# An eight-core Macaron layer: the split of z ahead of the gates, GpSimd held behind it, a reordered front, an earlier last load and a plain fp32 pair in the second stage

## The chip, the cores and the metric

One Trainium2 chip, all eight cores. Each core computes one sequence of the batch with its own copy of the weights; the cores do not speak to each other. The time is that of the slowest core, in device microseconds. Shown are three runs of the kernel before, 83.32, 83.98 and 84.17 us, and one profiled execution.

## The reference, cut to what matters

```python
x = x + 0.5 * ffn(layernorm(x))        # first stage of the kernel (k = 0)
x = x + retrieval(layernorm(x))        # between the stages
x = x + 0.5 * ffn(layernorm(x))        # second stage (k = 1), the same weights

def ffn(x):
    q, k, v = x @ Wq + bq, x @ Wk + bk, x @ Wv + bv
    a = softmax(q k^T / sqrt(128)) v @ Wo + bo
    z = x + a
    gates = softmax(z @ Wg + bg)                       # 8 experts
    h = relu(z @ W1[e] + b1[e])                        # 128 -> 512, every expert
    return z + sum_e gates[e] * (h @ W2[e] + b2[e])    # 512 -> 128
```

All in float32. One core has 256 tokens of 128 features. Every token goes through all 8 experts.

## The kernel before

Tokens lie in two tiles of 128. Most matrices are held transposed, features on partitions, so `z` is one tile of 128 x 256. An expert's 512 hidden features are four blocks of 128; two blocks are a **pair**, so there are 16 pairs in a stage (`NPAIR`), two for each expert. The products of a pair with W1 are its `up`, those with W2 its `down`. TensorE runs `up` of pair p and then `down` of pair p - 4 (`LAG`), so that four banks of PSUM are in flight.

Matmuls in plain fp32 are costly, so most pairs are split: a value is taken as a high part in fp32r (`whi`, `zhi`, `hhi`) and the rest (`wlo`, `zlo`, `hlo`), and three fp32r products (`up_high` L349 has two, `up_low` L362 the third) stand for one fp32 product. The first four pairs of stage 1 (`WHOLE_UP`) and the last pair of each stage are done whole, in plain fp32 (`up_whole` L332), the first of them by token tile, so that it starts when the first tile of z is there. In stage 2 the first two pairs are split; `up_high` for their first blocks runs ahead of the logits.

Who does what, each in the order of its own queue:

- SP issues the loads: x, the attention weights, experts 0 to 6 (`LOADS_FIRST` = 7). Then it waits for `gT` (the transposed gates), writes them to DRAM, reads them back spread over all partitions in two halves (`gbc`, L265), and only then loads expert 7 and the shapes for the retrieval (L268, L269).
- ScalarE casts the weights of experts 2 to 7 to `whi`, half an expert at a time (`cast_w_hi` L498, places in `CASTS_FIRST` and `CASTS_AT`), does `relu` for every pair, `hi` for most split pairs, the exponents, and the copy of `gT` (`GATES_EVAC_AT`, behind pair 2).
- VectorE computes z, its split (`split_z` L664, behind `gate_shift` L688), the residual, the gates (`gate_sum`, `gate_norm`), `lo` of every split pair and the gated sums. At the first sixteen-element steps of the gates it reads the logits from PSUM (`lg`) and then works between tiles in SBUF (`lsh`, `gts`).
- GpSimd makes `wlo` from `wraw` and `whi` (`split_w_lo` L844), half an expert at a time, as soon as ScalarE's cast is there. For experts 0 and 1 it issues casting loads instead (`cast_w_hi` L840), behind the arrival of expert 7.
- TensorE starts with 15 products of zeros (`WARM`) and has such fills at other places (`FILL`). It transposes x, computes `wvo` (Wv times Wo, L470 to L473) and then begins the attention: transposes of the normalised rows, two fills, queries and keys, scores, and so on. At pair 3 of stage 1 it transposes the gates (`gates_T` L420), which needs `gts`.

A bank of `up` comes free when `lo` (or, for whole pairs, `relu`) of the pair four before is done. VectorE's first gated product waits in its queue behind `lo` of pair 8.

Of the kernel before, what the change touches and what calls it, by code (L numbers as in the profile page):

```python
# [13 lines left out]
P = 128  # L14
# [17 lines left out]
FILL = {"xT": 0, "uT": 14, "q": 2, "probs": 8, "context": 2, "up": 4, "retrieval": 2}  # L32
# [13 lines left out]
GATES_EVAC_AT = (2, 2)  # L46
# [4 lines left out]
WHOLE_UP = 4  # L51
MODE = ((WHOLE,) * WHOLE_UP + (IN_BANK,) * (NPAIR - 1 - WHOLE_UP) + (WHOLE,),
# [9 lines left out]
CASTS_FIRST = ((2, 0), (2, 1))  # L62
# [3 lines left out]
LOADS_FIRST = 7  # L66
DPOW_AT = 11


def macaron(nc, x, experts, attn_weights, params, identity, decay_shapes, out, gate_rows):  # L70
    ctx = ExitStack()
    with ctx:
# [179 lines left out]
        @block.sync  # L252
        def _(sp):
            sp.dma_start(xs[:, :, :], x).then_inc(x_in, 16)
            sp.dma_start(wattn[:, :], attn_weights).then_inc(wattn_in, 16)
            for e in range(LOADS_FIRST):
                sp.dma_start(wraw[:, e, :, :], experts[:, e, :, :]).then_inc(w_in[e], 16)
            for k in range(PHASES):

                sp.wait_ge(gT_done, k + 1)  # L260
                sp.dma_start(gate_rows[k], gT[:, :]).then_inc(gate_rows_out, 16)
                sp.wait_ge(gate_rows_out, 16 * (k + 1))
                for i in range(GATE_HALVES):
                    es = slice(i * NE // GATE_HALVES, (i + 1) * NE // GATE_HALVES)
                    sp.dma_start(gbc[:, es, :], gate_rows[k, es, :].partition_broadcast(P)).then_inc(gbc_in[i], 16)  # L265
                if k == 0:
                    for e in range(LOADS_FIRST, NE):
                        sp.dma_start(wraw[:, e, :, :], experts[:, e, :, :]).then_inc(w_in[e], 16)  # L268
                    sp.dma_start(shp[:, :, :, :], decay_shapes).then_inc(shapes_in, 16)  # L269

            sp.wait_ge(x_done, TL)
            sp.dma_start(out, xs[:, :, :]).then_inc(stored, 16)
            sp.wait_ge(stored, 16)

        @block.tensor
        def _(pe):
# [5 lines left out]
            def attention(k):  # L282
# [6 lines left out]
                fill(FILL["q"])  # L289
# [39 lines left out]
                if k:  # L329
                    fill(FILL["up"])  # L330

# [17 lines left out]
            def up_high(k, p, i):  # L349

                e, d = p // PPE, (p % PPE) * PAIR + i
                if k == 0 and d == 0:
                    pe.wait_ge(w1hi_done[e], 1)
                if d == 0 and (k == 0 or e in DMA_CASTS):
# [15 lines left out]
            def up(k, p):  # L370
                if k == 0 and p < WHOLE_UP:
                    up_whole(k, p)
                    return
                if k == 0 and p == WHOLE_UP:
                    pe.wait_ge(zlo_done, 1)
                for i in range(PAIR):
                    if k == 0 or p >= PPE or i > 0:
                        up_high(k, p, i)
                    up_low(k, p, i)
# [90 lines left out]
            pe.wait_ge(wattn_in, 16)  # L470
            pe.matmul(up_ps[1][:, 0:P], wvT, wo, start=True, stop=True)
            pe.wait_ge(params_in, 16)
            pe.matmul(up_ps[1][:, P:P + 1], wo, pcol[:, COL_BV:COL_BV + 1], start=True, stop=True).then_inc(wvo_ready, 1)  # L473
            for k in range(PHASES):
                attention(k)

                if k:
                    pe.wait_ge(zhi_done, 1 + TL)
                    for p in range(PPE):
                        up_high(k, p, 0)  # L480
                    logits(k)
                    pe.wait_ge(zlo_done, k + 1)
                for p in range(NPAIR + LAG):
                    if p < NPAIR:
                        up(k, p)
                    if k == 0 and p == 0:
                        logits(k)
                    if p == GATES_T_AT[k]:
                        gates_T(k)
                    if p >= LAG:  # L490
                        down(k, p - LAG)
                fold(k)
                if k == 0:
                    retrieval()

        @block.scalar
        def _(act):
# [67 lines left out]
            for k in range(PHASES):  # L565
                attention(k)
                if k == 0:
                    for e, n in CASTS_FIRST:
                        cast_w_hi(e, n)
                for p in range(NPAIR):  # L570
                    relu(k, p)
                    if p == 0:
                        gate_exp(k)
# [26 lines left out]
        def _(dve):  # L600
# [23 lines left out]
            def attention(k):  # L624
# [25 lines left out]
                for i in range(TL):  # L650
                    dve.wait_ge(a_ready, TL * k + i + 1)
                    if i == 0:
                        dve.wait_ge(ub_done, k + 1)
                    if k == 0:
                        dve.tensor_tensor(zF[:, tile(i)], context_ps[i], ub[:, tile(i)], ALU.add).then_inc(z_done, 1)
                    else:
                        dve.tensor_tensor(zhi[:, tile(i)], context_ps[i], ub[:, tile(i)], ALU.add).then_inc(zhi_done, 1)
                if k:
                    for i in range(TL):
                        dve.tensor_tensor(zF[:, tile(i)], context_ps[i], ub[:, tile(i)], ALU.add).then_inc(z_done, 1)  # L660
                    dve.wait_ge(z_done, TL * (k + 1))
                    dve.tensor_tensor(zlo[:, :], zF[:, :], zhi[:, :].bitcast(F32), ALU.subtract).then_inc(zlo_done, 1)

            def split_z():  # L664
                dve.wait_ge(z_done, TL)
                dve.tensor_copy(zhi[:, :], zF[:, :]).then_inc(zhi_done, 1)
                dve.wait_ge(zhi_done, 1)
                dve.tensor_tensor(zlo[:, :], zF[:, :], zhi[:, :].bitcast(F32), ALU.subtract).then_inc(zlo_done, 1)  # L668

            def residual():  # L670
                dve.wait_ge(x2T_done, 1)
                dve.tensor_tensor(facc[:, :], zF[:, :], x2T[:, :], ALU.add).then_inc(facc_set, 1)  # L672

# [116 lines left out]
            for t in range(TL):  # L790
# [9 lines left out]
            dve.tensor_tensor(qk_scale[:, :], pcol[:, COL_QS:COL_QS + 1], pcol[:, COL_KS:COL_KS + 1], ALU.mult  # L800
                              ).then_inc(qk_scale_done, 1)
            dve.wait_ge(log_one_done, 1)
            dve.wait_ge(low_logit_done, 1)
            dve.tensor_tensor(log_decay, low_logit, log_one, ALU.subtract).then_inc(log_decay_done, 1)
            for k in range(PHASES):
                if k:
                    normalise(2)
                    attention(1)
                gate_shift(k)
                if k == 0:  # L810
                    split_z()
                    residual()
                for p in range(NPAIR):
                    if p == 0:
# [9 lines left out]
                    if p == 0:  # L824
# [9 lines left out]
        def _(pool):  # L834
# [28 lines left out]
            for e in range(len(DMA_CASTS), LOADS_FIRST):  # L863
# [4 lines left out]
            for e in range(LOADS_FIRST, NE):  # L868
# [54 lines left out]
```

## Time and profile before

| | us |
|---|---|
| median of three runs (range) | 83.98 (83.32 to 84.17) |
| profiled execution | 84.45 |
| its span on the slowest core, core 5 | 82.7 |
| spans of the eight cores | 79.3 to 82.7 |

| engine, core 5 | busy us | share of the span |
|---|---|---|
| TensorE | 75.4 | 91% |
| VectorE | 55.2 | 67% |
| ScalarE | 52.7 | 64% |
| GpSimd | 25.5 | 31% |

The span runs from the first to the last instruction of a core. A busy share is an average over stages with different limits: the chain of waits and the timeline of one stage tell which engine ends last there. Time stamps are microseconds from the start of the span. In a timeline, `x2` behind a row means two instructions merged, and what stands in brackets is the idle time before the row and what ended it. A plain fp32 matmul shows as two records.

### The profile page before, as it was taken

To read this page: it belongs to the slowest core of one execution; us is meant where nothing else is said; L and a number is where in the kernel's file an instruction comes from. 1 tells how busy PE (TensorE), PEld (TensorE's weight loads), DVE (VectorE), ACT (ScalarE), POOL (GpSimd) and SP (SyncE) were. 2 spreads that over 40 slices of the span, in tenths; PEclk is the share of its full clock that TensorE was granted. 3 is DMA by queue.
4 is the path that set the end of the run, shared out by engine and by line. 5 is a ranking of instruction groups with operands and counts; after the bars stand their busy time and mean duration, and the time that the engine had idled before them with its cause. 6 is when DMAs were issued, how large, how long until landed. Compare 5 with 4: busy or idle time off the path is not lost.

```text
span 82.7 us, 1580 instructions; the slowest of 8 cores (79.3 to 82.7 us)
## 1 busy us (share of the span) xinstructions
PE 75.4 (91%) x549; PEld 71.2 (86%) x549; DVE 55.2 (67%) x148; ACT 52.7 (64%) x131; POOL 25.5 (31%) x30
## 2 busy tenths in 40 slices
PE   4999999906999999999999969999999999999980
PEld 4998979605899999999998949899999999999950
DVE  1446734992088658797979836653858589999960
ACT  2435636964996999999306034714999999998000
POOL 1051003992999619499903120000000000000000
PEclk9999999999579999999999999999999999999999
DMA  1979999820099974910000000000003910000001
GB/s 11 269 180 198 311 319 327 317 81 8 4 61 198 394 298 83 392 48 0 0 0 0 0 0 0 0 8 0 0 4 131 319 65 0 0 0 0 4 0 63
DMA packets 2919, 8.46 MB, mean 102 GB/s; under 512 B 464, under 2 KB 864, under 8 KB 2912
## 3 DMA queue, kind: packets, MB, share of 16 engines
q1 hardware_dynamic: 2336, 7.23, 30.2%
q0 software_dynamic: 288, 1.05, 4.0%
q10 hardware_dynamic: 288, 0.09, 0.4%
q8 instruction: 4, 0.07, 0.3%
q14 instruction: 3, 0.02, 0.1%
HBM read 8.22 MB, written 0.15 MB: 101 GB/s over the span
## 4 chain that ended last, share of the span: by engine, by line
PE 79%; DVE 11%; issue 4%; POOLq 1%; POOL 1%; ACT 1%
PE up_ps L359 9%; PE up_ps L365 8%; PE up_ps L360 8%; PE down_ps L395 8%; PE down_ps L407 8%; PE down_ps L408 7%; PE down_ps L411 7%; PE up_ps L280 7%; PE down_ps L305 2%; DVE facc L672 2%; DVE zlo L668 2%; PE down_ps L318 1%; PE up_ps L346 1%; PE down_ps L326 1%; PE up_ps L326 1%
## 5 line engine op out<-in xcount | busy, mean ns | idle before, releaser
L851 POOL TENSOR_TENSOR wlo<-wraw,whi 128x512 fp32r<-128x512 f32 (+1 forms) x16 | 20.0, 1279 | 9.7 <-ACT whi L501 8.6
L544 ACT ACTIVATE hF<-up_ps,pcol 128x256 f32<-128x256 f32 x42 | 17.1, 469 | 2.8 <-PE up_ps L365 2.8
L359 PE MATMUL up_ps<-zhi,wlo 128*128 128x256 f32 x56 | 17.0, 305 | 0.0
L360 PE MATMUL up_ps<-zhi,whi 128*128 128x256 f32 x56 | 15.9, 285 | 0.0
L365 PE MATMUL up_ps<-zlo,whi 128*128 128x256 f32 x56 | 15.8, 286 | 0.0
L407 PE MATMUL down_ps<-hhi,wlo 128*128 128x256 f32 x52 | 14.7, 283 | 0.0
L408 PE MATMUL down_ps<-hhi,whi 128*128 128x256 f32 x52 | 14.6, 281 | 0.0
L411 PE MATMUL down_ps<-hlo,whi 128*128 128x256 f32 x52 | 14.6, 280 | 0.0
L280 PE MATMUL up_ps<-zeros 128*128 128x256 f32 x59 | 11.3, 336 | 1.2 <-DVE zeros L788 1.2
L686 DVE TENSOR_TENSOR hlo<-hF,hhi 128x512 fp32r<-128x512 f32 x15 | 10.3, 689 | 3.0 <-ACT hhi L551 2.6
L359 PEld LDWEIGHTS up_ps<-zhi,wlo 128*128 128x128 f32 x56 | 10.8, 193 | 0.4
L360 PEld LDWEIGHTS up_ps<-zhi,whi 128*128 128x128 f32 x56 | 10.8, 193 | 0.2
L365 PEld LDWEIGHTS up_ps<-zlo,whi 128*128 128x128 f32 x56 | 10.7, 193 | 0.0
L280 PEld LDWEIGHTS up_ps<-zeros 128*128 128x128 f32 x59 | 9.3, 230 | 1.2 <-DVE zeros L788 1.2
L407 PEld LDWEIGHTS down_ps<-hhi,wlo 128*128 128x128 f32 x52 | 9.8, 188 | 0.0
L408 PEld LDWEIGHTS down_ps<-hhi,whi 128*128 128x128 f32 x52 | 9.8, 188 | 0.0
L411 PEld LDWEIGHTS down_ps<-hlo,whi 128*128 128x128 f32 x52 | 9.8, 188 | 0.0
L686 DVE TENSOR_TENSOR hlo<-up_ps,hhi 128x512 fp32r<-128x512 f32 x11 | 7.6, 688 | 3.1 <-ACT hhi L551 2.2
L544 ACT ACTIVATE up_ps<-up_ps,pcol 128x256 f32<-128x256 f32 x22 | 8.9, 442 | 0.8 <-PE up_ps L365 0.7
L501 ACT CAST whi<-wraw 128x512 fp32r<-128x512 f32 (+1 forms) x12 | 6.9, 594 | 1.5 <-DMA wraw<-experts 1.5
L395 PE MATMUL down_ps<-hF,wraw 128*128 128x256 f32 x24 | 7.2, 432 | 0.0
L551 ACT CAST hhi<-hF 128x512 fp32r<-128x512 f32 x11 | 6.8, 622 | 0.3
(133 smaller groups left out, 117.5 us busy)
## 6 DMA issues: line engine op xcount, KB each, us to landing
wraw<-experts SPq DMA_DIRECT2D x8, 512.0 KB, 10.8
gbc<-gate_rows SPq DMA_DIRECT2D x4, 512.0 KB, 5.5
whi<-experts POOLq DMA_DIRECT2D x2, 512.0 KB, 4.6
shp<-decay_shapes SPq DMA_DIRECT2D x1, 384.0 KB, 8.5
wattn<-attn_weights SPq DMA_DIRECT2D x1, 260.0 KB, 3.0
xs<-x_rows SPq DMA_DIRECT2D x1, 128.0 KB, 2.5
out_rows<-xs SPq DMA_DIRECT2D x1, 128.0 KB, 1.7
ident_t<-identity ACTq DMA_DIRECT2D x1, 64.0 KB, 2.7
```

What stands on the lines that cost most here:

```text
L280: pe.matmul(up_ps[2][:, 0:SEQ], zeros[:, 0:P], zeros[:, :], start=True, stop=True)
L359: pe.matmul(dst, w1lo[:, e, tile(d)], zhi[:, :], start=True, stop=False)
L360: pe.matmul(dst, w1hi[:, e, tile(d)], zhi[:, :], start=False, stop=False)
L365: last = pe.matmul(pair_bank(k, p)[:, i * SEQ:(i + 1) * SEQ], w1hi[:, e, tile(d)], zlo[:, :], start=False, stop=True)
L395: last = pe.matmul(dst, wraw[:, e, 1, tile(d)], kept(k, p)[:, i * SEQ:(i + 1) * SEQ], start=(d == 0), stop=(d == DQ - 1))
L407: pe.matmul(dst, w2lo[:, e, tile(d)], hhi[:, slot(k, p), cols], start=(d == 0), stop=False)
L408: pe.matmul(dst, w2hi[:, e, tile(d)], hhi[:, slot(k, p), cols], start=False, stop=False)
L411: last = pe.matmul(dst, w2hi[:, e, tile(d)], hlo[:, slot(k, p), cols], start=False, stop=(d == DQ - 1))
L501: act.copy(whi[:, e, n, cols], wraw[:, e, n, cols]).then_inc((w1hi_done, w2hi_done)[n][e], 1)
L544: act.activation(h, up, ACT.Relu, bias=pcol[:, COL_B1 + n:COL_B1 + n + 1]).then_inc(relu_done, 1)
L686: dve.tensor_tensor(hlo[:, slot(k, p), :], h, hhi[:, slot(k, p), :].bitcast(F32), ALU.subtract).then_inc(lo_done, 1)
L851: pool.tensor_tensor(wlo[:, e, n, cols], wraw[:, e, n, cols], whi[:, e, n, cols].bitcast(F32), ALU.subtract).then_inc((w1lo_done, w2lo_don ...
```

## The change

What it does, part by part:

- `split_z` runs in both stages directly behind z and ahead of the gates. In stage 1 the gates are finished (`gate_sum`, `gate_norm`) before the residual, and the two small scales of the retrieval (`qk_scale`, `log_decay`) come behind that.
- GpSimd waits for `zlo` before it splits the first weights.
- ScalarE casts only the first half of expert 2 ahead of pair 0 and the second half behind it, ahead of the gates' exponent; `gT` is copied behind pair 3 instead of pair 2.
- TensorE: `wvo` is computed behind the first transposes of the attention, in place of two fills; two fills stand where it was.
- SP issues expert 7 with the other loads, ahead of the gate rows.
- Stage 2: its first pair is done whole, in plain fp32 by token tile, followed by the logits; the fills ahead of it and the early `up_high` are gone.

```diff
-FILL = {"xT": 0, "uT": 14, "q": 2, "probs": 8, "context": 2, "up": 4, "retrieval": 2}
+FILL = {"xT": 2, "uT": 14, "q": 2, "probs": 8, "context": 2, "retrieval": 2}
-GATES_EVAC_AT = (2, 2)
+GATES_EVAC_AT = (3, 2)
+WHOLE_UPS = (WHOLE_UP, 1)
-CASTS_FIRST = ((2, 0), (2, 1))
+CASTS_FIRST = (2, 0)
+CAST_AHEAD_OF_GATES = (2, 1)
-LOADS_FIRST = 7
+CASTS_AHEAD_OF = 7
...
-            for e in range(LOADS_FIRST):
+            for e in range(NE):
                 sp.dma_start(wraw[:, e, :, :], experts[:, e, :, :]).then_inc(w_in[e], 16)
...
-                    for e in range(LOADS_FIRST, NE):
-                        sp.dma_start(wraw[:, e, :, :], experts[:, e, :, :]).then_inc(w_in[e], 16)
...
-                fill(FILL["q"])
+                if k == 0:
+                    pe.wait_ge(wattn_in, 16)
+                    pe.matmul(up_ps[1][:, 0:P], wvT, wo, start=True, stop=True)
+                    pe.wait_ge(params_in, 16)
+                    pe.matmul(up_ps[1][:, P:P + 1], wo, pcol[:, COL_BV:COL_BV + 1], start=True, stop=True
+                              ).then_inc(wvo_ready, 1)
+                else:
+                    fill(FILL["q"])
...
-                if k:
-                    fill(FILL["up"])
...
-                if k == 0 and p < WHOLE_UP:
+                if p < WHOLE_UPS[k]:
                     up_whole(k, p)
                     return
-                if k == 0 and p == WHOLE_UP:
-                    pe.wait_ge(zlo_done, 1)
+                if p == WHOLE_UPS[k]:
+                    pe.wait_ge(zlo_done, k + 1)
                 for i in range(PAIR):
-                    if k == 0 or p >= PPE or i > 0:
-                        up_high(k, p, i)
+                    up_high(k, p, i)
                     up_low(k, p, i)
...
-                if k:
-                    pe.wait_ge(zhi_done, 1 + TL)
-                    for p in range(PPE):
-                        up_high(k, p, 0)
-                    logits(k)
-                    pe.wait_ge(zlo_done, k + 1)
-                for p in range(NPAIR + LAG):
+                up(k, 0)
+                logits(k)
+                for p in range(1, NPAIR + LAG):
...
                 if k == 0:
-                    for e, n in CASTS_FIRST:
-                        cast_w_hi(e, n)
+                    cast_w_hi(*CASTS_FIRST)
                 for p in range(NPAIR):
                     relu(k, p)
+                    if k == 0 and p == 0:
+                        cast_w_hi(*CAST_AHEAD_OF_GATES)
                     if p == 0:
                         gate_exp(k)
...
-                    if k == 0:
-                        dve.tensor_tensor(zF[:, tile(i)], context_ps[i], ub[:, tile(i)], ALU.add).then_inc(z_done, 1)
-                    else:
-                        dve.tensor_tensor(zhi[:, tile(i)], context_ps[i], ub[:, tile(i)], ALU.add).then_inc(zhi_done, 1)
-                if k:
-                    for i in range(TL):
-                        dve.tensor_tensor(zF[:, tile(i)], context_ps[i], ub[:, tile(i)], ALU.add).then_inc(z_done, 1)
-                    dve.wait_ge(z_done, TL * (k + 1))
-                    dve.tensor_tensor(zlo[:, :], zF[:, :], zhi[:, :].bitcast(F32), ALU.subtract).then_inc(zlo_done, 1)
+                    dve.tensor_tensor(zF[:, tile(i)], context_ps[i], ub[:, tile(i)], ALU.add).then_inc(z_done, 1)
...
             attention(0)
-            dve.tensor_tensor(qk_scale[:, :], pcol[:, COL_QS:COL_QS + 1], pcol[:, COL_KS:COL_KS + 1], ALU.mult
-                              ).then_inc(qk_scale_done, 1)
-            dve.wait_ge(log_one_done, 1)
-            dve.wait_ge(low_logit_done, 1)
-            dve.tensor_tensor(log_decay, low_logit, log_one, ALU.subtract).then_inc(log_decay_done, 1)
+            split_z(0)
             for k in range(PHASES):
                 if k:
                     normalise(2)
                     attention(1)
+                    split_z(1)
                 gate_shift(k)
                 if k == 0:
-                    split_z()
+                    gate_sum(k)
+                    gate_norm(k)
                     residual()
+                    retrieval_scales()
                 for p in range(NPAIR):
-                    if p == 0:
+                    if k and p == 0:
                         gate_sum(k)
...
-                    if p == 0:
+                    if k and p == 0:
                         gate_norm(k)
...
+            pool.wait_ge(zlo_done, 1)
-            for e in range(len(DMA_CASTS), LOADS_FIRST):
+            for e in range(len(DMA_CASTS), CASTS_AHEAD_OF):
                 split_w_lo(e)
```

`retrieval_scales` holds the lines for `qk_scale` and `log_decay` that are taken out above.

## Rows read from the trace of the kernel before

**Rows 1.** Spans and mean granted TensorE clock of three cores.

```profile
core 0: 80.8 us, clock 1.000
...
core 4: 79.6 us, clock 1.000
core 5: 82.7 us, clock 0.979
```

**Rows 2.** Waits, core 5: engine, line, awaited: us in total, times, longest.

```profile
PE down_ps L423 <- DVE gts L707: 2.8, 1, 2.8
```

**Rows 3.** Chain that ended last, core 5, 12 to 28 us: start, us, what.

```profile
12.30 1.13 PE up_ps L346 x8
13.43 0.36 PE down_ps L417 x4
...
14.23 0.80 DVE lsh L696
...
18.37 0.85 DVE gts L707
...
19.65 0.19 PE up_ps L359
...
24.48 0.12 PE up_ps L359
...
26.05 0.12 PE up_ps L359
```

**Rows 4.** Timeline of GpSimd, core 5: start, us, what, idle before.

```profile
13.73 5.46 POOL L851 TENSOR_TENSOR wlo<-wraw,whi 128x512 fp32r<-128x512 f32 x4 [7.13 <-ACT whi L501]
```

**Rows 5.** Stretch, length, busy by engine, granted clock, DMA share, GB/s, core 5.

```profile
20.00:24.00 4.00, 4.00 (x17) 3.53 (x16) 0.93 (x2) 4.00 (x11) 3.35 (x3) 0.57 0.44 23
```

**Rows 6.** Timeline of ScalarE, core 5.

```profile
13.03 1.14 ACT L501 CAST whi<-wraw 128x512 fp32r<-128x512 f32 x2 [1.50 <-DMA wraw<-experts]
...
15.19 0.60 ACT L501 CAST whi<-wraw 128x512 fp32r<-128x512 f32 x1
...
19.69 0.36 ACT L559 COPY gT<-down_ps 8x256 f32<-8x256 f32 x1 [1.91 <-PE down_ps L423]
19.96 1.13 ACT L501 CAST whi<-wraw 128x512 fp32r<-128x512 f32 x2
```

**Rows 7.** Timelines of ScalarE (first row) and VectorE, core 4.

```profile
18.23 1.13 ACT L501 CAST whi<-wraw 128x512 fp32r<-128x512 f32 x2
...
14.20 1.14 DVE L696 TENSOR_TENSOR lsh<-lg,nlmx 128x16 f32<-128x16 f32 x1
...
27.58 0.48 DVE L716 SCALAR_TENSOR_TENSOR down_ps<-down_ps,pcol,gbc 128x256 f32<-128x256 f32 x1
...
30.65 0.69 DVE L686 TENSOR_TENSOR hlo<-up_ps,hhi 128x512 fp32r<-128x512 f32 x1 [0.67 <-ACT hhi L551]
...
38.77 0.61 DVE L741 SCALAR_TENSOR_TENSOR end_gated<-down_ps,pcol,gbc 128x128 f32<-128x128 f32 x2
```

**Rows 8.** Timeline of VectorE, core 5: the end of stage 1.

```profile
41.98 0.61 DVE L741 SCALAR_TENSOR_TENSOR end_gated<-down_ps,pcol,gbc 128x128 f32<-128x128 f32 x2 [0.20 <-PE down_ps L395]
```

**Rows 9.** Timeline of VectorE, core 5: z's first tile in both stages.

```profile
11.87 0.29 DVE L655 TENSOR_TENSOR zF<-up_ps,ub 128x128 f32<-128x128 f32 x1 [1.24 <-PE up_ps L326]
...
54.38 0.29 DVE L657 TENSOR_TENSOR zhi<-up_ps,ub 128x128 fp32r<-128x128 f32 x1 [1.22 <-PE up_ps L326]
```

**Rows 10.** DMA issues of `gbc` in stage 1, core 5.

```profile
DMA to landing us min/median/max: 6.4/6.8/7.3
```

**Rows 11.** Timeline of core 0: `wvo`, the scores, z's first tile.

```profile
5.47 0.80 PE L471 MATMUL up_ps<-wattn 128*128 128x128 f32 x2 [0.30 <-DMA wattn<-attn_weights]
...
9.05 1.77 PE L305 MATMUL down_ps<-kT,qT 128*128 128x128 f32 x8
...
13.68 0.29 DVE L655 TENSOR_TENSOR zF<-up_ps,ub 128x128 f32<-128x128 f32 x1 [1.21 <-PE up_ps L326]
```

**Rows 12.** Chain that ended last, core 5, 54.5 to 57.5 us.

```profile
57.34 0.12 PE up_ps L359
```

More of the change, by code:

```diff
@@ L353, in up_high @@
                     pe.wait_ge(w1hi_done[e], 1)
-                if d == 0 and (k == 0 or e in DMA_CASTS):
+                if d == 0 or p == WHOLE_UPS[k]:
                     pe.wait_ge(w1lo_done[e], 1)
@@ L468, in _ @@
             fill(FILL["xT"])
[L470 to L473, printed above, removed]
             for k in range(PHASES):
                 attention(k)
-                if k:
-                    pe.wait_ge(zhi_done, 1 + TL)
-                    for p in range(PPE):
-                        up_high(k, p, 0)
-                    logits(k)
-                    pe.wait_ge(zlo_done, k + 1)
-                for p in range(NPAIR + LAG):
+                up(k, 0)
+                logits(k)
+                for p in range(1, NPAIR + LAG):
                     if p < NPAIR:
                         up(k, p)
-                    if k == 0 and p == 0:
-                        logits(k)
                     if p == GATES_T_AT[k]:
@@ L653, in attention, with split_z @@
                         dve.wait_ge(ub_done, k + 1)
-                    if k == 0:
-                        dve.tensor_tensor(zF[:, tile(i)], context_ps[i], ub[:, tile(i)], ALU.add).then_inc(z_done, 1)
-                    else:
-                        dve.tensor_tensor(zhi[:, tile(i)], context_ps[i], ub[:, tile(i)], ALU.add).then_inc(zhi_done, 1)
-                if k:
-                    for i in range(TL):
-                        dve.tensor_tensor(zF[:, tile(i)], context_ps[i], ub[:, tile(i)], ALU.add).then_inc(z_done, 1)
-                    dve.wait_ge(z_done, TL * (k + 1))
-                    dve.tensor_tensor(zlo[:, :], zF[:, :], zhi[:, :].bitcast(F32), ALU.subtract).then_inc(zlo_done, 1)
-            def split_z():
-                dve.wait_ge(z_done, TL)
+                    dve.tensor_tensor(zF[:, tile(i)], context_ps[i], ub[:, tile(i)], ALU.add).then_inc(z_done, 1)
+            def split_z(k):
+                dve.wait_ge(z_done, TL * (k + 1))
                 dve.tensor_copy(zhi[:, :], zF[:, :]).then_inc(zhi_done, 1)
-                dve.wait_ge(zhi_done, 1)
+                dve.wait_ge(zhi_done, k + 1)
                 dve.tensor_tensor(zlo[:, :], zF[:, :], zhi[:, :].bitcast(F32), ALU.subtract).then_inc(zlo_done, 1)
@@ L672, in residual, with retrieval_scales @@
                 dve.tensor_tensor(facc[:, :], zF[:, :], x2T[:, :], ALU.add).then_inc(facc_set, 1)
+            def retrieval_scales():
+                dve.tensor_tensor(qk_scale[:, :], pcol[:, COL_QS:COL_QS + 1], pcol[:, COL_KS:COL_KS + 1], ALU.mult
+                                  ).then_inc(qk_scale_done, 1)
+                dve.wait_ge(log_one_done, 1)
+                dve.wait_ge(low_logit_done, 1)
+                dve.tensor_tensor(log_decay, low_logit, log_one, ALU.subtract).then_inc(log_decay_done, 1)
             def hi(k, p):
@@ L867, in _ @@
                 cast_w_hi(e)
-            for e in range(LOADS_FIRST, NE):
+            for e in range(CASTS_AHEAD_OF, NE):
                 split_w_lo(e)
```

## The prediction

> **What bounds the kernel now.** I read the spans of the cores first [rows 1]: core 5 ends last at 82.7 us, core 4 needs 79.6. So the time is that of the worst of eight cores, and a change pays by what it takes from the worst. Then the waits [rows 2]: TensorE stood 2.8 us once, for `gts` on VectorE. The chain of waits [rows 3] shows why: after the logits it runs over VectorE, where operations of two SBUF inputs last several times their work. `lsh` and `gts` took 0.80 and 0.85 us for 16 elements a row. GpSimd was splitting weights beside them, four halves in 5.46 us, 1.37 each [rows 4], and each stalled operation ended about where one of these halves ended. Behind the stall TensorE's granted clock was 0.57 from 20 to 24 us, that is mostly the lower level, 1.2 GHz [rows 5].
>
> The stall is not the whole price. ScalarE has its own queue: on core 5 it stood before the `gT` copy and began the casts of expert 4 at 19.96 [rows 6]; on core 4 it began them at 18.23 and ran without a gap until the stage ended at 38.77 [rows 7], 20.54 us later. The other cores with an early expert 7 agree within 0.1. On core 5 the same stretch took 22.02, up to 41.98 [rows 8], as its slower TensorE kept ScalarE waiting. From the end of stage 1 to the end of the span it is 40.83 us on core 4 (79.6 less 38.77) and 40.7 on core 5. I therefore count in ScalarE's time: it is next in line once TensorE's stall is gone.
>
> **The change, part by part.**
>
> Stage 1, the split of z ahead of the gates, GpSimd behind it. z's second tile is done on core 5 0.75 us after the first began (11.87 [rows 9], 0.46 between them, 0.29 each); `zhi` 0.28 and `zlo` 0.42 (their lengths in the timeline without GpSimd beside them) put `zlo` at about 13.4. GpSimd cannot begin before the first cast of expert 2 is done, 13.03 plus 0.6 [rows 6], so its new wait costs nothing here; queued behind it are only weight splits. On a core with an earlier expert (core 4, cast at 12.1) it starts 0.4 later than now; its next deadline is the fifth pair on TensorE at 16.7, 2 us after. Then `lsh` asks at 14.0 and still waits for the first half's end at 14.9, to finish at 15.03 as now. The second cast now comes behind the first relu pair (13.55 plus 0.72), ends at 14.8, and the second half can't start before it. `gate_exp` and the cast of (3,0) therefore stay at 15.07 and 15.19. On core 4, where `lsh` today sits through both halves (1.14 us [rows 7]), it gets in between: its chain of ScalarE moves 0.75 earlier.
>
> `gts` now asks at 15.7 instead of 18.37, waits for the second half and is there at about 16.4; TensorE comes to the transposes at 16.3 to 16.48. The stall of 2.8 goes, with it the low clock, under which two pairs took 4.83 us (19.65 to 24.48) against 1.57 for the one behind (to 26.05 [rows 3]): TensorE's own path shortens by 2.8 plus 1.7.
>
> ScalarE: the second relu pair, the cast of (3,1) and the third pair keep their times behind 15.19. It was free at 17.78 then (19.69 less 1.91 idle); work that waits in its queue starts 0.12 ahead of the end before it, so the casts of expert 4 begin at 17.66, where they stood at 19.96 [rows 6]. The `gT` copy (0.27 in the queue, 19.69 to 19.96) moves behind them and the fourth pair. So the end of stage 1 is 17.66 + 20.54 + 0.27 = 38.47, against 41.98: **3.51 us less**. TensorE alone would reach it by about 37.9 (gates at 16.4 for 0.25, four pairs of 1.57, eight of twelve products of 0.117, then three downs of half that and one of 0.86), so ScalarE binds. This work hides: the residual, `qk_scale` and `log_decay` on VectorE, which move behind the gates, each behind one half of GpSimd: 17.9, 19.1, 20.4, and the next work of VectorE is the fifth pair's relu at 20.9; the splits for experts 4 to 6 (done by 26.6, each 1.5 ahead of its pair); expert 7's load, which now lands behind expert 6 at about 19 instead of 30.5.
>
> SP's queue: the eighth load is issued behind the seventh, at 6.2 us; nothing waits on SP until `gT`. Gate rows: `gT` starts at 19.4 (0.3 earlier), their first half is issued at 21.2 and may take 6.4 [rows 10], landing at 27.6. VectorE wants it where core 4 did, 9.35 behind the casts of expert 4 (27.58 less 18.23 [rows 7]), at 27.3; it has 0.67 idle two pairs on [rows 7], so up to 0.7 late costs nothing. Without the expert's 512 KB behind it the half should come sooner.
>
> Front: the two products for `wvo` leave the queue ahead of the transposes (0.65 us); two fills (0.43) stand there, and the products replace two fills behind. On core 5 that is 0.1 to 0.2, and hidden, as ScalarE waits for expert 2. On core 0 it matters: `wvo` stood 0.3 for its weights, up to 5.47, with the transposes behind it; the score products still took 1.77 us there where core 5 needs 1.19 for the same eight, and z came at 13.68, against 11.87 on core 5 [rows 9, 11]. Behind the transposes the products come at about 6.0, with the loads in, and nothing stands idle. I take core 0 to come near the others: stage 1 ends at 38.4 there too. Bounds: nothing, and its ScalarE keeps its times, or all of 1.6.
>
> Stage 2, its first pair as plain fp32 by token tile: it was four products ahead of the logits, and eight behind. In stage 1 this form takes 1.13 us for the pair and 0.36 for the logits [rows 3]; started 0.43 behind z's first tile, as there (12.30 less 11.87 [rows 9]), that is 54.38 + 0.43 + 1.49 = 56.30, just where the logits end now. z's halves are ready at 55.9. Behind it stand six products of 0.117 instead of the present 1.04 us up to the third pair at 57.34 [rows 12]: **0.34 less**. The four fills removed lay in TensorE's idle time. Bounds: 0, if VectorE binds the tail, to 0.34; I take 0.34, since relu of the first pair starts 0.9 earlier.
>
> Sum: core 5: 82.7 - 3.51 - 0.34 = 78.85; cores 0 to 7 by the same sum 78.4 to 78.9. Around the span lie 84.45 - 82.7 = 1.75, which gives 80.6; I forecast **80.7** for the worst of eight. The profiled execution is 0.47 above the median of 83.98; the cores that stalled made it so, and I don't subtract that.
>
> The Trainium skill (SBUF — State Buffer, "SBUF: two separate sides") calls the port pair of VectorE and GpSimd an exclusive lock: an operation of VectorE with two SBUF inputs is shut out for a whole instruction of GpSimd, and the other way round. The trace agrees [rows 3, 4]: 16 elements cost 0.80. By that rule the three operations moved behind the gates each pay up to 1.37 us where now two of them run ahead of it, which speaks against this change; that is rival D.
>
> **The rivals.**
>
> B, the front does not heal on every core (0.18). One core keeps core 0's slow products up to the scores; its z comes at about 13.0, GpSimd is held until 14.5, `lsh` is through at 15.8, and everything comes 0.85 later: 80.7 + 0.9 = 81.6. For it: core 0 today. Against: cores with the same wait for weights got over it by themselves.
>
> C, the eighth load takes bandwidth from expert 2 (0.08). If it were shared fully, 512 KB at 320 GB/s are 1.6 us on a landing at 12.9; the cast heads ScalarE's queue, and the chain behind it slides by 1.4: 82.1. Against: the loads are issued in turn and land in turn. [...]
>
> D, VectorE arrives late with its moved work (0.05). If each of the three misses a gap once more, three more halves, it is free at 24 instead of 20.4, and the banks of pairs 5 to 7 come late; ScalarE has caught up but for 0.5: 81.2.
>
> E, `lsh` misses the gap on the slowest core (0.06), because the second cast is ready before the first half ends: plus one half, 1.3: 82.0. Core 4 shows it today.
>
> F, slower than before (0.04): the gate rows. VectorE stands at the first gate with the low halves of later pairs queued behind it, whose banks TensorE needs. Past 27.9 every microsecond of lateness is one of the time. It decides from a landing 10.8 us after the issue: 27.9 + 4.1 less 21.2, the 4.1 being what lies between 80.7 and 84.8, 1% above the median. With 11.5 the time is 80.7 + 4.8 = 85.5. The longest landing of such a half is 7.3 [rows 10]. GpSimd's two casting loads now start at 26.6, beside it, instead of 30.7.
>
> **How the numbers follow.** The forecast has 0.57; 0.02 is for the change gaining nothing measurable. A measurement tells about 1% from no change, 0.84 us, as the runs lie 0.85 apart. B to E all end below 83.1: faster 0.94, same 0.02, slower 0.04. The range goes from 79.8 (the half-microsecond between the profiled execution and the median, and a front that gains) to 82.2, above C and E.
>
> **What would show it.** `gts` done by 16.5 and no wait of TensorE for it above 0.3; granted clock 1.00 on all cores at 20 us; casts of expert 4 at 17.4 to 17.7; ScalarE without gaps from there and the last gated sum at 38.2 to 38.6; no core above 79.2; the third pair of stage 2 2.6 us behind z's first tile instead of 2.96; z on every core by 12.3. I am wrong if TensorE or VectorE, not ScalarE, sets the end of stage 1, if a core's z comes at 13, or if VectorE waits at the first gate.

## The result, and the profile after

The changed kernel takes 81.12 us (median of 4 runs, 80.82 to 81.40) where the kernel before took 83.97 in the same comparison: a ratio of 0.9673, with a 95% interval of 0.9608 to 0.9737. The forecast was 80.7, the range 79.8 to 82.2; the measured 81.12 lies in it. The profiled execution took 80.98 us, its slowest core 79.2. All eight cores lie within 0.7 us, where they were 3.4 apart, and the granted clock is near 1.00 on all of them [rows 1]. In some executions, of any kernel, the cores of a whole die run at a lower clock; the medians and ranges below hold them, the ratios leave them out, and the other executions are called undisturbed. Three cores of the view of spans:

```profile
core 0: 78.9 us, clock 0.997
...
core 3: 79.2 us, clock 1.000
...
core 5: 79.1 us, clock 1.000
```

TensorE's wait for `gts`, 2.8 us in [rows 2], is gone on core 5; the waits of TensorE on core 3, the slowest, show what is left of it:

```profile
PE down_ps L415 <- DVE hlo L680: 0.5, 2, 0.3
PE down_ps L427 <- DVE gts L701: 0.2, 1, 0.2
```

With it went the low clock: 20 to 24 us on core 5, granted clock (third figure from the end) 1.00 against 0.57 [rows 5], and 29 records of products instead of 17:

```profile
20.00:24.00 4.00, 4.00 (x29) 3.79 (x28) 2.87 (x5) 4.00 (x11) 4.00 (x4) 1.00 0.17 38
```

The timeline of VectorE on core 5. `gts` starts 2.6 us earlier than in [rows 3] and is done at 16.50; `residual` slips in right behind it in its bare 0.41, and only `qk_scale` pays a half of GpSimd. The end of stage 1 is the last row, 3.48 us earlier than in [rows 8]:

```profile
14.54 0.57 DVE L690 TENSOR_TENSOR lsh<-lg,nlmx 128x16 f32<-128x16 f32 x1
...
15.79 0.71 DVE L701 TENSOR_TENSOR gts<-lex,lrc 128x16 f32<-128x16 f32 x1
16.42 0.41 DVE L659 TENSOR_TENSOR facc<-zF,x2T 128x256 f32<-128x256 f32 x1
16.76 1.24 DVE L662 TENSOR_TENSOR qk_scale<-pcol 128x1 f32<-128x1 f32 x1
17.92 0.14 DVE L666 TENSOR_TENSOR dcy<-dcy 128x1 f32<-128x1 f32 x1
...
27.68 0.49 DVE L710 SCALAR_TENSOR_TENSOR down_ps<-down_ps,pcol,gbc 128x256 f32<-128x256 f32 x1 [0.27 <-DMA gbc<-gate_rows]
...
38.50 0.60 DVE L735 SCALAR_TENSOR_TENSOR end_gated<-down_ps,pcol,gbc 128x128 f32<-128x128 f32 x2
```

ScalarE on the same core. The first cast of expert 2 and that of (3,0) lie where they were; the casts of expert 4 come 2.24 us earlier than in [rows 6], and expert 7 is there when ScalarE wants it, at 27.92:

```profile
13.00 0.62 ACT L495 CAST whi<-wraw 128x512 fp32r<-128x512 f32 x1 [1.17 <-DMA wraw<-experts]
...
15.26 0.60 ACT L495 CAST whi<-wraw 128x512 fp32r<-128x512 f32 x1
...
17.72 1.15 ACT L495 CAST whi<-wraw 128x512 fp32r<-128x512 f32 x2
19.48 0.34 ACT L553 COPY gT<-down_ps 8x256 f32<-8x256 f32 x1
...
27.92 0.62 ACT L495 CAST whi<-wraw 128x512 fp32r<-128x512 f32 x1
```

The page's shares of the chain that ended last (TensorE had 79% before, ScalarE 1%):

```profile
PE 50%; ACT 24%; DVE 9%; issue 8%; DMA 3%; POOL 2%; POOLq 1%; DVEq 0%; ACTq 0%
```

A quarter of the chain is now ScalarE's, its relus and weight casts in stage 1. On core 3, the slowest, expert 2 landed late: ScalarE's first cast of it begins 1.46 us behind z's first tile, GpSimd's first half ends later for it, and `lsh` waits for that half:

```profile
13.12 0.62 ACT L495 CAST whi<-wraw 128x512 fp32r<-128x512 f32 x1 [1.80 <-DMA wraw<-experts]
...
14.03 1.16 DVE L690 TENSOR_TENSOR lsh<-lg,nlmx 128x16 f32<-128x16 f32 x1
```

### The profile page after: what moved, and what is told of

Read it like the earlier page. It is cut to its first block, busy times and chain, and to the rows that moved or that the text cites. A ratio compares the mean times of both kernels' runs of the same rounds, so it can differ in the third digit from the quotient of the medians.

```text
span 79.2 us, 1583 instructions; the slowest of 8 cores (78.5 to 79.2 us)
## 1 busy us (share of the span) xinstructions
PE 73.8 (93%) x547; PEld 69.1 (87%) x547; DVE 54.4 (69%) x147; ACT 52.5 (66%) x131; POOL 25.2 (32%) x30
## 3 DMA queue, kind: packets, MB, share of 16 engines
q0 software_dynamic: 288, 1.05, 4.8%
## 4 chain that ended last, share of the span: by engine, by line
PE 50%; ACT 24%; DVE 9%; issue 8%; DMA 3%; POOL 2%; POOLq 1%; DVEq 0%; ACTq 0%
ACT up_ps L538 10%; ACT whi L495 7%; PE down_ps L415 5%; PE down_ps L412 5%; PE down_ps L411 5%; PE up_ps L364 5%; PE up_ps L365 4%; PE up_ps L370 4%; DMA xs<-x_rows 3%; PE up_ps L351 3%; ACT hF L538 3%; PE down_ps L312 2%; ACT hhi L545 2%; PE down_ps L399 2%; PE up_ps L280 2%
## 5 line engine op out<-in xcount | busy, mean ns | idle before, releaser
L364 PE MATMUL up_ps<-zhi,wlo 128*128 128x256 f32 x54 | 16.0, 297 | 0.0
L365 PE MATMUL up_ps<-zhi,whi 128*128 128x256 f32 x54 | 15.1, 280 | 0.0
L370 PE MATMUL up_ps<-zlo,whi 128*128 128x256 f32 x54 | 15.1, 279 | 0.0
L280 PE MATMUL up_ps<-zeros 128*128 128x256 f32 x55 | 10.5, 338 | 1.2 <-DVE zeros L782 1.2
L364 PEld LDWEIGHTS up_ps<-zhi,wlo 128*128 128x128 f32 x54 | 10.2, 188 | 0.2
L365 PEld LDWEIGHTS up_ps<-zhi,whi 128*128 128x128 f32 x54 | 10.2, 188 | 0.1
L370 PEld LDWEIGHTS up_ps<-zlo,whi 128*128 128x128 f32 x54 | 10.1, 188 | 0.0
L280 PEld LDWEIGHTS up_ps<-zeros 128*128 128x128 f32 x55 | 8.8, 233 | 1.2 <-DVE zeros L782 1.2
L710 DVE SCALAR_TENSOR_TENSOR down_ps<-down_ps,pcol,gbc 128x256 f32<-128x256 f32 x14 | 6.8, 484 | 0.0
```

Of the source, the lines that this page charges most:

```text
L280: pe.matmul(up_ps[2][:, 0:SEQ], zeros[:, 0:P], zeros[:, :], start=True, stop=True)
L370: last = pe.matmul(pair_bank(k, p)[:, i * SEQ:(i + 1) * SEQ], w1hi[:, e, tile(d)], zlo[:, :], start=False, stop=True)
```

## The experiments

All edits are made to the changed kernel. Where I compare stretches, I take them core by core from the profiles: the time from z's first tile to the last gated sum of stage 1 ("z to finish") is 26.30 to 26.34 us on seven cores of the changed kernel and 26.93 on core 3. It depends on expert 2. On those seven cores the first cast of it begins at most 0.9 us behind z; in the repeat of the same kernel, further down, one core is so and has 26.33, and the other seven have that cast 1.0 to 1.9 us behind z and 26.46 to 27.06. From the casts of expert 4 to the finish it is 20.75 to 20.79 on all 16 cores. So a stretch is compared with one of the same lateness of expert 2.

**The old order of VectorE.** The split of z goes back behind the gate shift, the gate sums and the division behind the residual, and GpSimd isn't held.

```
-            split_z(0)
+            retrieval_scales()
 ...
-                    gate_sum(k)
-                    gate_norm(k)
+                    split_z(0)
                     residual()
-                    retrieval_scales()
 ...
-                    if k and p == 0:
+                    if p == 0:
 ...
-            pool.wait_ge(zlo_done, 1)
```

> The changed kernel with VectorE's order of before in stage 1 (scales, gate shift, split of z, residual, and only then the gates' sum and norm) and GpSimd not held. Theory: two-SBUF-input operations again queue behind GpSimd's halves one by one, gts is there at 18.5 to 19.2 instead of 16.4, TensorE waits 2 to 2.8 us for it and partly falls to its lower clock, stage 1 ends 2 to 3 us later than 38.5 on the worst core: 83.0 to 83.8 us. Rival (the gain came from the load, the front and the cast order): 81.1 to 81.6.

Measured: 84.38 us (84.20 to 85.79, 6 runs) beside 84.57 for the kernel before: nearly the whole gain is gone, more than the 83.0 to 83.8 of the expectation. Every execution has cores at a clock of 0.957 to 0.98, so there is no ratio; but that clock is this kernel's doing, as one profile shows. VectorE's timeline on core 2 of it, with `zlo`, the residual and `gts`, and then the row of core 2 from 20 to 24 us:

```profile
14.78 0.43 DVE L655 TENSOR_TENSOR zlo<-zF,zhi 128x256 fp32r<-128x256 f32 x1
15.13 1.49 DVE L659 TENSOR_TENSOR facc<-zF,x2T 128x256 f32<-128x256 f32 x1
...
16.93 0.84 DVE L701 TENSOR_TENSOR gts<-lex,lrc 128x16 f32<-128x16 f32 x1
```

```profile
20.00:24.00 4.00, 4.00 (x28) 3.74 (x28) 3.17 (x5) 4.00 (x11) 4.00 (x5) 1.00 0.46 151
```

The same two views on core 5:

```profile
15.14 1.38 DVE L655 TENSOR_TENSOR zlo<-zF,zhi 128x256 fp32r<-128x256 f32 x1
16.44 1.48 DVE L659 TENSOR_TENSOR facc<-zF,x2T 128x256 f32<-128x256 f32 x1
...
18.23 0.85 DVE L701 TENSOR_TENSOR gts<-lex,lrc 128x16 f32<-128x16 f32 x1
```

```profile
20.00:24.00 4.00, 4.00 (x18) 3.56 (x16) 1.38 (x2) 2.36 (x6) 3.97 (x4) 0.57 0.45 98
```

The two differ in operations that missed their gap between GpSimd's halves: `zlo`, 0.43 or 1.38, and `lsh` ahead of it, 0.17 or 0.74. On core 2 TensorE waits 1.2 us for `gts`, keeps its clock, and z to finish is 26.91. On core 5 it waits 2.7, the clock falls, and it is 30.04. Core 4 separates the two prices: it waits 2.8 with the clock at 1.00, and z to finish is 28.52:

```profile
PE down_ps L427 <- DVE gts L701: 2.8, 1, 2.8
...
20.00:24.00 4.00, 4.00 (x28) 3.77 (x28) 2.20 (x4) 3.56 (x9) 4.00 (x4) 1.00 0.13 26
```

So here a wait of 1.2 costs 0.6, one of 2.8 costs 2.2, and the low clock 1.5 more. Cores 0, 1 and 3, which waited 2.6 and lost the clock too, have 29.89 to 29.91, and core 6 is as core 2. Core 7 waited 1.4 and has 27.66, but its expert 2 came 2.5 us behind z, so it prices nothing.

**GpSimd not held.**

```
-            pool.wait_ge(zlo_done, 1)
```

> The changed kernel without GpSimd's wait for zlo. Theory: the hold costs and gains nothing, since GpSimd waits for expert 2's cast until about 13 anyway; where the expert is early, zlo meets the first half but nothing waits for it before 16.7: 80.9 to 81.3, the last gated sum within 0.2 of 38.5. Rival (the hold is what keeps VectorE free): lsh or gts later by a half of GpSimd on the worst core, 82.0 to 82.5.

Measured: 81.72 us (81.23 to 82.25), ratio 0.9682 (0.9563 to 0.9800). In the profile z to finish is 26.17 to 26.21 on seven cores, 0.13 shorter than with the hold, and 26.97 on core 1, where expert 2 was late. The hold gains nothing, then. The median is above the 80.9 to 81.3 of the expectation; two of the four executions have one slow core (80.2 and 80.5). In the profiled one of the two that core lost its time ahead of z (its z came at 13.51, the others' at 11.46 to 11.98); for the other it isn't shown.

**Both casts of expert 2 ahead of the first relu.**

```
                     cast_w_hi(*CASTS_FIRST)
+                    cast_w_hi(*CAST_AHEAD_OF_GATES)
 ...
-                    if k == 0 and p == 0:
-                        cast_w_hi(*CAST_AHEAD_OF_GATES)
```

> The changed kernel with both casts of expert 2 ahead of the first relu pair, as before. Theory: on cores where expert 2 is early GpSimd has its second half ready when the first ends, lsh asks in between and sits through both (1.1 us instead of 0.56), and everything behind it on ScalarE comes 0.6 to 1.0 later there; where the expert is late the first relu pair comes 0.4 later but lsh sets the pace. Worst core 79.3 to 80.1, time 81.3 to 82.0. Rival (the place of the cast is free): 81.1.

Measured: 82.49 us (81.38 to 88.53), ratio 0.9706 (0.9583 to 0.9829); the undisturbed executions gave 82.49, 81.38 and 81.67. The first of these has a core with z at 13.82. z to finish is 26.29 to 26.54 on six cores and 26.85 and 26.97 on the two where expert 2 landed 1.4 and 1.5 us behind z; core 3 of the changed kernel, at 1.5, has 26.93. At the same lateness the place of this cast is worth nothing that shows, and rival E's 1.3 did not come.

**The old front.**

```
-FILL = {"xT": 2, ...
+FILL = {"xT": 0, ...
```

with the two products for `wvo` ahead of the transposes again, and the fills of `q` for both.

> The changed kernel with the front of before (wvo ahead of the attention, no fills there, two fills behind the transposes). Theory: on cores whose attention weights come late the first matmuls stay slow, z's first tile comes at 12.5 to 13.7 instead of 11.6 to 12.2, and stage 1 ends up to 1.2 us later there; the worst of eight: 81.3 to 82.3. Rival (front hidden behind expert 2's landing at 12 to 13): 81.1, all z tiles by 12.3 too.

Measured: 82.50 us (82.30 to 82.64), ratio 0.9781 (0.9706 to 0.9857). 9 of its 32 spans (8 cores, 4 executions) are 80.4 to 80.9, the others at most 79.5, and each execution has at least one. Core 7 is such a core; TensorE's timeline of its front:

```profile
5.84 0.80 PE L467 MATMUL up_ps<-wattn 128*128 128x128 f32 x2 [0.67 <-DMA wattn<-attn_weights]
6.43 0.42 PE L469 MATMUL up_ps<-pcol,wattn 128*128 128x1 f32 x2
6.72 0.45 PE L288 MATMUL up_ps<-ident_t,u 128*128 128x128 f32 x1
...
8.57 0.63 PE L294 MATMUL up_ps<-uT,wattn 128*128 128x128 f32 x2
9.00 0.63 PE L295 MATMUL up_ps<-uT,wattn 128*128 128x128 f32 x2
```

And the same of the changed kernel, core 5:

```profile
6.20 0.33 PE L288 MATMUL up_ps<-ident_t,u 128*128 128x128 f32 x1 [0.60 <-DVE u L616]
...
7.46 0.39 PE L301 MATMUL up_ps<-uT,wattn 128*128 128x128 f32 x2
7.69 0.39 PE L302 MATMUL up_ps<-uT,wattn 128*128 128x128 f32 x2
```

Two products take 0.63 against 0.39 up to the scores at 9.4, which are slow too (1.68 against 1.19), and z comes at 13.96 against 12.17. The waits are alike, 0.67 and 0.60, so the wait alone doesn't do it. The granted clock's row says 1.00 here on both, so the level isn't shown for this stretch.

**The changed kernel again**, on the chip of the next three.

> The changed kernel once more, as the measure for the others of this chip. Theory: 81.1 us, and of all core spans none above 80, since z's first tile comes before 12.4 us on every core. Rival (the slow early products are as likely in it as in the kernel with the old front): in about one of three executions of a core the span is 80.3 to 80.9, and the median is 82.3 to 82.6.

Measured: 81.77 us (81.16 to 88.56), ratio 0.9680 (0.9546 to 0.9814); undisturbed 81.16, 81.41 and 82.13, the last with one core at 80.3. The expectation of none above 80 fell, the rival's one in three too. On this chip, over the undisturbed executions of three kernels with the new front (this repeat, no hold, both casts first), 4 of 80 spans are above 80, 80.2 to 80.7, against 9 of 32 with the old one; the kernel with more products on TensorE, below, has 4 of 32. The old front was run on this chip alone. In the first comparison, whose chip isn't known, and with the old stage 2, on another chip, none of 80 spans of the new front is above 80; those can't be set against the 9.

**Two casts more on ScalarE.**

```
+                    if k == 0 and p in (6, 7):
+                        act.copy(spare[:, :], wraw[:, 2, 0, :])
```

> ScalarE does two more casts of 128x512 in stage 1, behind the relu of the seventh and the eighth pair, into a tile that nobody reads. Theory (ScalarE binds from the casts of expert 4 to the end of stage 1): each costs what its 0.60 us take in the queue, some 0.50, so the end of stage 1 and the time move by 1.0: 82.0 to 82.3. Rival (TensorE binds, ScalarE's chain only looks closed because it follows TensorE): 0 to 0.3, 81.1 to 81.4.

Measured: 82.78 us (81.89 to 83.59), ratio 0.9735 (0.9591 to 0.9880); its undisturbed executions gave 81.89 and 82.18, against 81.16 to 82.13 for the repeat. ScalarE and VectorE on core 0:

```profile
17.66 1.15 ACT L496 CAST whi<-wraw 128x512 fp32r<-128x512 f32 x2
...
39.46 0.61 DVE L738 SCALAR_TENSOR_TENSOR end_gated<-down_ps,pcol,gbc 128x128 f32<-128x128 f32 x2
```

From the casts of expert 4 to the finish it is 21.80, and 21.80 to 21.83 on all cores, against 20.75 to 20.79 in the changed kernel: 1.03 us on core 0, which is what two such casts take in ScalarE's queue (0.51 each from start to start).

**Eight products more on TensorE.**

```
+                    if k == 0 and p in (4, 6):
+                        for _ in range(4):
+                            pe.matmul(dst, zeros[:, 0:P], zeros[:, :], start=True, stop=True)
```

> TensorE does eight more products of 128x256 with zeros in stage 1, four ahead of the down products of the fifth pair and four ahead of those of the seventh, 0.117 us each and 0.94 in all. Theory (ScalarE binds, TensorE has slack that opens again at every pair): 0 to 0.3, 81.1 to 81.4. Rival (TensorE binds): 0.9, 82.0.

Measured: 81.86 us (81.24 to 82.42), ratio 0.9713 (0.9587 to 0.9838). Core 0:

```profile
17.46 1.15 ACT L498 CAST whi<-wraw 128x512 fp32r<-128x512 f32 x2
...
38.21 0.60 DVE L738 SCALAR_TENSOR_TENSOR end_gated<-down_ps,pcol,gbc 128x128 f32<-128x128 f32 x2
```

The same stretch is 20.75 here, and 20.75 to 20.86 on six cores, 21.01 and 21.02 on two: 0.0 to 0.24 for 0.94 us of products. ScalarE binds stage 1, not TensorE. The time is above the 81.1 to 81.4 of the expectation: two of the four executions have two cores at 80.4 to 80.6, and neither was profiled, so their cause isn't shown.

**Expert 7's high part by a casting load**, issued by GpSimd behind its splits for expert 3.

```
-            5: ((6, 0),), 6: ((6, 1),), 9: ((7, 0),), 10: ((7, 1),)}
-DMA_CASTS = (0, 1)
+            5: ((6, 0),), 6: ((6, 1),)}
+DMA_CASTS = (0, 1, 7)
 ...
+                if e == CAST_7_BEHIND:
+                    pool.wait_ge(w_in[NE - 1], 16)
+                    cast_w_hi(NE - 1)
```

> The high part of expert 7 comes by a casting load that GpSimd issues behind its splits for expert 3, as experts 0 and 1 of stage 2 do; ScalarE loses two casts (0.62 and 0.41 us, some 0.83 in its queue). Theory (ScalarE binds): up to 0.8 less, cut short by TensorE, which alone would end about 0.4 earlier: 80.3 to 80.8. Rival 1: the casting load shares the DMA engines with the gate rows, the first gate comes late, and VectorE's low parts behind it: 81.5 to 82.5. Rival 2 (ScalarE doesn't bind): 81.1.

Measured: 83.48 us (83.01 to 84.22, 10 runs), ratio 0.9906 (0.9853 to 0.9959). Rival 1, and more of it. VectorE's first gate on core 6:

```profile
30.98 0.49 DVE L711 SCALAR_TENSOR_TENSOR down_ps<-down_ps,pcol,gbc 128x256 f32<-128x256 f32 x1 [3.79 <-DMA gbc<-gate_rows]
```

The gate rows of stage 1 took 9.9 and 10.6 us from issue to landing on that core, behind a casting load issued at 20.5; in the changed kernel core 6's took 3.8 and 5.0. Over all cores it is 6.3 to 10.6 here and 3.8 to 7.1 there. Behind the wait core 6's granted clock was 0.65 from 32 to 36 us, and its z to finish is 29.81; the other cores have 26.39 to 28.53. This is the mechanism of rival F, made by another transfer.

**Expert 7 late again.**

```
-            for e in range(NE):
+            for e in range(NE - 1):
 ...
+                    sp.dma_start(wraw[:, NE - 1, :, :], experts[:, NE - 1, :, :]).then_inc(w_in[NE - 1], 16)
```

> Expert 7's load goes back behind the issue of the gate rows' first half, all else as changed. Theory: it lands near 30, as in the kernel before, ScalarE's cast of (7,0), which the changed kernel begins at 27.9 to 28.0, waits some 2 us for it, and the relu and high parts of the eleventh pair on stand behind it: stage 1 ends 1.5 to 2 later, 82.6 to 83.2. Rival (its place is hidden, the cast order makes up for it): 81.1 to 81.5.

Measured: 83.64 us (83.52 to 84.56, 10 runs), ratio 0.9925 (0.9892 to 0.9957). ScalarE's cast of (7,0) on core 5, and VectorE's finish:

```profile
30.56 0.62 ACT L496 CAST whi<-wraw 128x512 fp32r<-128x512 f32 x1 [2.51 <-DMA wraw<-experts]
...
41.51 0.61 DVE L736 SCALAR_TENSOR_TENSOR end_gated<-down_ps,pcol,gbc 128x128 f32<-128x128 f32 x2 [0.29 <-PE down_ps L400]
```

z to finish is 29.29 against 26.34; over the cores it is 26.89 to 30.16, with waits for expert 7 of 0.35 to 2.83. TensorE stands still behind that wait in turn, 2.0 us on core 5, and there and on core 7 its clock falls: on core 5 it was 0.79 from 32 to 36 us. The time is past the 82.6 to 83.2 of the expectation, which had no fall of the clock. Without this one line of the change, three quarters of the gain are lost.

**The old start of stage 2.**

```
-WHOLE_UPS = (WHOLE_UP, 1)
+WHOLE_UPS = (WHOLE_UP, 0)
 ...
+                    for p in range(PPE):
+                        up_high(k, p, 0)
+                    logits(k)
+                    pe.wait_ge(zlo_done, k + 1)
```

with the four fills ahead, and, on VectorE, `zhi` straight from the context bank ahead of `zF` in stage 2.

> Stage 2 starts as in the kernel before: z's high part first, four high products ahead of the logits, eight behind. Theory: from z's first tile in stage 2 to the last gated sum it is 24.65 on each core, as before, against 24.33 to 24.40 in the changed kernel, so the time is 0.3 longer: 81.4 to 81.7. Rival (the tail is bound by VectorE and gives nothing): the stretch stays at 24.4.

Measured: 81.20 us (81.09 to 81.56, 6 runs), ratio 0.9621 (0.9582 to 0.9661). The stretch in stage 2 is 24.63 to 24.68 on all cores (core 5: 51.03 to 75.66), against 24.33 to 24.40 in the changed kernel; so the 0.3 is there in the trace. The time doesn't show it: 81.2 is the changed kernel's own 81.1 within their scatter. No repeat of the changed kernel was run on the chip of this one, so 0.3 can't be told by the times.

**Two of ScalarE's casts on VectorE**, which stands idle from 18.1 to 21.1.

```
-CASTS_AT = {0: ((3, 0),), 1: ((3, 1),), 2: ((4, 0), (4, 1)), 3: ((5, 0),), 4: ((5, 1),),
+CASTS_AT = {0: ((3, 0),), 1: ((3, 1),), 2: ((4, 0),), 4: ((5, 1),),
 ...
+                    for e, n in CASTS_ON_DVE:
+                        dve.wait_ge(w_in[e], 16)
+                        dve.tensor_copy(whi[:, e, n, :], wraw[:, e, n, :]).then_inc((w1hi_done, w2hi_done)[n][e], 1)
```

> Two of ScalarE's casts of stage 1, (4,1) and (5,0), go to VectorE, behind its scales, where it stands idle from 18.1 to 20.9 us. Theory (ScalarE binds stage 1): it is spared some 1.0, TensorE and VectorE take over as the bound about 0.5 earlier than the present end: 80.3 to 80.8. Rival 1: the gate rows, which keep nearly their place while the first gate is wanted 0.5 to 1.0 sooner, hold VectorE: 81.0. Rival 2: the casts on VectorE last a GpSimd half each and more (1.3), GpSimd's order slips, 81.5.

Measured: 79.96 us (79.66 to 80.10), ratio 0.9466 (0.9422 to 0.9510), better than either kernel. VectorE on core 5, then the page's shares of the chain:

```profile
17.89 2.94 DVE L809 CAST whi<-wraw 128x512 fp32r<-128x512 f32 x2
...
26.57 0.49 DVE L711 SCALAR_TENSOR_TENSOR down_ps<-down_ps,pcol,gbc 128x256 f32<-128x256 f32 x1 [0.31 <-DMA gbc<-gate_rows]
...
37.54 0.61 DVE L736 SCALAR_TENSOR_TENSOR end_gated<-down_ps,pcol,gbc 128x128 f32<-128x128 f32 x2
```

```profile
PE 85%; DVE 5%; issue 4%; POOLq 1%; POOL 1%; ACT 1%
```

z to finish is 25.46, 0.88 less, and from the finish to z of stage 2 it is 12.40 instead of 12.57: 1.05 together. That is more than the expectation had, which let TensorE stop the gain at 0.5. ScalarE has left the chain and TensorE binds. The casts do pay a half of GpSimd each, 1.47 us apiece, as rival 2 said; but on core 5 they end at 20.83, the next high part stands right behind them, and no core's stretch is longer for it. Rival 1's wait is there too, up to 1.40 us at the first gate of core 3, and cost nothing: that core's stretch is 25.48.

**The same, with `gT` copied one pair sooner.**

```
-GATES_EVAC_AT = (3, 2)
+GATES_EVAC_AT = (2, 2)
```

> As the kernel with two casts on VectorE, and ScalarE copies gT behind the third pair's relu instead of the fourth's. Theory: the copy is made at 17.9 instead of 19.0, the first half of the gate rows lands about 1.1 sooner, at 26 to 26.5, and no gate waits for it on any core: 80.2 to 80.6, at or below the kernel without this step. Rival (TensorE sets the end by then): the same as without it, within 0.1.

Measured: 80.12 us (80.02 to 81.47), ratio 0.9486 (0.9440 to 0.9532). No gate waits any more on any core, and z to finish is 25.45 to 25.48, as without it. The rival holds, within the noise of the times.

## Why the prediction held, and where it was off

The stall and the clock: `gts` done at 16.50 (16.4 said), no wait on core 5, 0.2 on core 3, clock 1.00. The experiment with the old order of VectorE shows that this order is the cause, and the one without the hold that it is the order and not the hold. Putting the old order back costs about 3 us and the late load alone 2.1 to 2.5, together more than the gain: each of the two is needed for it.

ScalarE next in line: casts of expert 4 at 17.72 (17.66 said), 20.78 from there to the finish (20.81 said), finish at 38.50 (38.47 said). How close the finish came is in part luck: z came 0.30 later on core 5 than before (12.17) where the prediction had it 0.1 to 0.2 earlier, and this hid behind GpSimd's first half, for which `lsh` waits in any case. The two experiments with added work show that it binds: 1.03 us out of 1.03 on ScalarE, 0 to 0.24 of 0.94 on TensorE.

The step that missed is expert 7's load. The prediction counted it among the work that hides and gave it no price, and took its 20.54 from core 4, where expert 7 happened to be early enough. The experiment with the late load shows that the sum holds only because the load was moved: 2.1 us of the time hang on it by the two ratios (0.9925 and 0.9673), 2.5 by the medians. The trace of before had it: its cores 1 and 2, which kept their clock, waited 0.64 and 0.42 us for expert 7. Core 5 was too late to wait.

Expert 2's landing is the other term that was left out. The prediction let it decide when GpSimd starts, with core 5's value, and priced a later one in rival C alone. In the profiles it puts 0.1 to 0.7 us on z to finish wherever the first cast begins 1 us or more behind z, and core 3, the slowest of the changed kernel, is such a core. Rival C, that the eighth load holds expert 2 back, isn't borne out: that cast begins at 11.61 to 13.12 in the changed kernel and at 11.92 to 13.27 in the kernel before.

VectorE's moved work: one operation paid a half of GpSimd, not three. VectorE was free at 18.1 rather than 20.4. This is the idle time that the best version uses. By the Trainium skill (SBUF — State Buffer, "SBUF: two separate sides") whichever engine starts first keeps the ports for its instruction. The trace agrees: the residual, queued right behind `gts`, started at 16.42 in the same gap and took 0.41, and `qk_scale`, next in the queue, took 1.24 for one element a row. Not every queued operation slips in: in the old order the residual stood as closely behind `zlo` and took 1.48 and 1.49 above.

The hold of GpSimd: costed at nothing, and it is 0.13 the wrong way. TensorE alone: the terms that the prediction lists for it add up to 37.1, not to the 37.9 that it states (16.4, 0.25, 6.28, 11.23, 2.11 and 0.86). Measured, 37.9 was too high by some 0.6, as the version that TensorE binds has core 5 at 37.54 with z at 12.08, which with the prediction's z of 11.87 is 37.33.

The front: core 0's z came at 12.10, as said, and rival B stayed away in this comparison. The term was undersized in what it means for the time: taken as one core's affair, hidden on core 5, it is 0.9 us of the time by the ratios (0.9781 against 0.9673, and against 0.9680 for the repeat on the same chip), since every execution of the old front has a slow core. The intervals of these ratios overlap, so the size is rough; the count of slow cores, 9 of 32 against 4 of 80, is the firmer evidence. B still happens, in 4 of the 20 undisturbed executions of the changed kernel and its near variants, about as often as its 0.18 said, though all four fell on one chip.

Stage 2: 0.24 to 0.32 core by core instead of 0.34. And one term was missing: from the finish of stage 1 to z of stage 2 it is 12.58 on core 5, against 12.40 before. Cores on which TensorE was the last, as core 5 was, have 12.40 or 12.41, in the kernel before (core 7 too) and on six cores of the best version (12.43 on the two others); where ScalarE binds it is 12.54 to 12.58, and TensorE's load of `facc` as weights waits 0.4 us for VectorE's last addition to it. So the core's sum is 82.7 - 3.48 - 0.3 + 0.18 = 79.1, as measured, where the prediction had 78.85; the rest of the difference to 81.12 is that the slowest of eight varies from run to run.

## What to carry to other kernels

When a stall is taken away, go down the queue of the engine that is next in line and ask of each operand whether it is there at the new time; a transfer that looks hidden may be hidden by the stall alone. Show the bound by adding work to each engine in turn: the one that pays in full is it, and work moved from it to an idle engine is the next gain, even at a worse price per operation. With eight cores the time is that of the slowest, so a slow start that takes 9 core spans in 32 was paid in every execution.

## What the runs showed of the hardware

- With the old order of VectorE a wait of TensorE of 1.2 to 1.4 us left its granted clock at 1.00 on all three cores with it. Of the five cores that waited 2.6 to 2.8, four fell to 0.57 to 0.60 for 20 to 24 us, most of it at 1.2 GHz, and one did not. With expert 7 late, a wait of 2.0 us lowered it on core 5 (0.79 from 32 to 36 us) and left it at 1.00 on core 0.
- Early products took 0.63 us for two where others took 0.39, up to 9.4 us on core 7 with the old front, on single cores, after a wait of 0.3 to 0.9 us near 6 us; other cores had a wait of 0.4 or 0.6 without it. What decides between them is open.
- A cast of 128x512 on VectorE from SBUF to SBUF, with one input, took 1.47 us beside GpSimd's splits, where a cast from PSUM took 0.68 and the 128x256 cast of z, ahead of the splits, 0.29.
- A half of the gate rows of stage 1, 512 KB, landed in 3.8 to 7.1 us over the cores of the changed kernel, and in 6.3 to 10.6 with a casting load ahead of it.
